# Products of two token stages dealt over the steps of a turn, and their banks and buffers released at other points

## The edit

The products of a turn are put on other steps: a list of (step, count) pairs for each product (`LIN`, `QUERY`, `UPDATE`, `OUT`, `ROUTER`, `NARROW`) tells how many of its matmuls a step issues, through the new function `dealt`. The first half of the linear and of the out product goes to `spare`, the second to the second bank of `wide`. The split of the linear's input into high and low parts is made one turn earlier, so the first stage has one more turn ahead. The query turn's steps move. `masked` gets a fourth buffer; a score bank is released by the mask (`least_ok`) instead of the exponential (`prob_ok`), and three score banks rotate across turns.

```diff
         val = sb("val", [TC, TJ, C])
-        masked = sb("masked", [P, 3, T])
+        masked = sb("masked", [P, 4, T])
         probs = sb("probs", [P, 4, T])
...
             w = Counts(eng)
-            for t in range(-2, B + 2):
+            for t in range(-3 if first else -2, B + 2):
                 body(t, w, live(t))
...
-        Q_TURN, Q_HI, Q_LO, Q_DONE = ((28, 2), (1, 1)), ((29, 2), (2, 1)), ((30, 2), (3, 1)), (9, 1)
+        Q_TURN, Q_HI, Q_LO, Q_DONE = ((30, 2), (2, 1)), ((31, 2), (3, 1)), ((0, 1), (4, 1)), (9, 1)
+
+        def dealt(steps, n):
+
+            done = 0
+            for step, count in steps:
+                if step == n:
+                    return done, done + count
+                done += count
+            return 0, 0
+
+        LIN = (((3, 3), (4, 4), (6, 4), (7, 4), (8, 3), (10, 4), (11, 2)),
+               ((12, 2), (14, 3), (15, 3), (16, 1), (18, 4), (19, 4), (20, 2), (22, 5)))
+        QUERY, UPDATE = ((23, 12), (24, 12)), ((26, 8), (27, 8), (28, 8))
+        OUT = (((3, 2), (4, 2), (6, 3), (7, 3), (10, 2)), ((11, 4), (12, 4), (14, 4)))
+        ROUTER, NARROW = ((19, 8), (20, 8), (22, 8)), ((20, 1), (22, 2), (23, 5), (24, 3), (26, 5), (27, 4), (28, 4))
...
                 if first and on(2):
-                    if on(1):
+                    sp.dma_start(xb[0:S, :], io["x"][t + 2]).then_inc(ld_x, 16)
+                if first and on(3):
+                    if on(2):
                         sp.wait_ge(xt_free, w.next(xt_free))
-                    sp.dma_start(xt[:], io["xT"][t + 2]).then_inc(ld_xt, 16)
-                    sp.dma_start(xb[0:S, :], io["x"][t + 2]).then_inc(ld_x, 16)
+                    sp.dma_start(xt[:], io["xT"][t + 3]).then_inc(ld_xt, 16)
                 if on(0):
...
                     load_queries(t, 1)
+                if on(1):
+                    store_queries(w, t + 1, 0)
                 if on(1):
...
                     add_bias(0)
-                    pool.wait_ge(x_hi_ok, w.next(x_hi_ok))
-                    p.tensor_tensor(x_lo[:], xt[:], x_hi[:].bitcast(F32), ALU.subtract).then_inc(split_x, 1)
-                    pool.drain().then_inc(xt_free, 1)
+                    add_bias(1)
                 if first and on(-2):
...
                 if first and on(2):
-                    add_bias(1)
                     root(w, 0)
...
                     residual(w, 0)
+                if first and on(3):
+                    pool.wait_ge(x_hi_ok, w.next(x_hi_ok))
+                    p.tensor_tensor(x_lo[:], xt[:], x_hi[:].bitcast(F32), ALU.subtract).then_inc(split_x, 1)
+                    pool.drain().then_inc(xt_free, 1)
...
-            def score(w, n):
+            def score(t, w, n):
                 u, gi = divmod(n, 4)
...
                     pe.wait_ge(ld_kq[gq], w.next(ld_kq[gq], 16 * 8))
-                pe.matmul(scores[0:S, n % 3, 0:TP], qrep[:, gq, r, gi, :], krep[:, 4 * gq + gi, :],
+                pe.matmul(scores[0:S, (NH * t + n) % 3, 0:TP], qrep[:, gq, r, gi, :], krep[:, 4 * gq + gi, :],
                           start=True, stop=True).then_inc(score_ok, 1)
...
                 if this if n >= 4 else last:
+                    pe.wait_ge(prob_ok, w.next(prob_ok))
                     turn((n - 4) % NH)
...
-            def head_scored(w, n, on):
-                if on(-1) and n < 2:
-                    pe.wait_ge(prob_ok, w.next(prob_ok, 2 - n))
+            def head_scored(t, w, n, on):
                 if on(0):
-                    if n >= 3:
-                        pe.wait_ge(prob_ok, w.next(prob_ok))
-                    score(w, n)
+                    if NH * t + n >= 3:
+                        pe.wait_ge(least_ok, NH * t + n - 2)
+                    score(t, w, n)
...
-            def linear(w, n, on):
-                if n in (17, 25) and on(2):
+            def linear(t, w, n, on):
+                if not on(2):
+                    return
+                if n in (14, 25):
                     pe.wait_ge(lin_read, w.next(lin_read))
-                if n == 11 and on(2):
+                if n == 3:
+                    if on(-2):
+                        pe.wait_ge(ra_ok, t - 1)
                     pe.wait_ge(split_x, w.next(split_x))
-                for h, n0 in ((0, 11), (1, 17)):
-                    if n0 <= n < n0 + 4 and on(2):
-                        i = 6 * (n - n0)
-                        mm = products(wide[0:S, 1, :], (x_hi, x_lo), (w0_hi, w0_lo), slice(512 * h, 512 * h + 512), KT, i, i + 6)
-                        if i == 18:
+                for h, bank in enumerate((spare, wide[:, 1, :])):
+                    i, j = dealt(LIN[h], n)
+                    if i < j:
+                        mm = products(bank[0:S, :], (x_hi, x_lo), (w0_hi, w0_lo), slice(512 * h, 512 * h + 512), KT, i, j)
+                        if j == 3 * KT:
                             mm.then_inc(lin_ok, 1)
...
                         tokens_turned(t, 1, spare)
-                    if n == 25:
+                    if n == 23:
                         pe.wait_ge(lo2_ok, w.next(lo2_ok))
-                        products(spare[0:BOT, UH:UH + S], (wq_hi, wq_lo), (tT_hi, tT_lo), slice(0, S), KT, 0, 3 * KT)
-                    if 26 <= n < 29:
-                        i = 8 * (n - 26)
-                        mm = products(spare[0:S, 0:UH], (tT_hi, tT_lo), (wu_hi, wu_lo), slice(0, UH), KT, i, i + 8)
-                        if n == 28:
+                    i, j = dealt(QUERY, n)
+                    if i < j:
+                        mm = products(spare[0:BOT, UH:UH + S], (wq_hi, wq_lo), (tT_hi, tT_lo), slice(0, S), KT, i, j)
+                        if j == 3 * KT:
+                            mm.then_inc(query_ok, 1)
+                    if n == 26:
+                        pe.wait_ge(qaug_ok, w.next(qaug_ok))
+                    i, j = dealt(UPDATE, n)
+                    if i < j:
+                        mm = products(spare[0:S, 0:UH], (tT_hi, tT_lo), (wu_hi, wu_lo), slice(0, UH), KT, i, j)
+                        if j == 3 * KT:
                             mm.then_inc(gate_h_ok, 1)
...
             def routed_ffn(t, w, n, on):
-                if on(-2):
-                    if n == 0:
+                if on(-1):
+                    if n == 31:
                         pe.wait_ge(gated_ok, w.next(gated_ok))
...
                         mm.then_inc(gatedT_ok, 1)
-                    if n == 4:
+                if on(-2):
+                    if n == 3:
                         pe.wait_ge(z_lo_ok, w.next(z_lo_ok))
-                    if 4 <= n < 8:
-                        i = 3 * (n - 4)
-                        mm = products(spare[0:S, :], (z_hi, z_lo), (b_hi, b_lo), slice(0, 512), 4, i, i + 3)
-                    if 11 <= n < 14:
-                        i = 4 * (n - 11)
-                        mm = products(wide[0:S, 1, :], (z_hi, z_lo), (b_hi, b_lo), slice(512, 1024), 4, i, i + 4)
-                    if n in (7, 13):
-                        mm.then_inc(out_ok, 1)
-                    if n in (16, 17):
-                        pe.wait_ge(out_read, w.next(out_read))
+                    for h, bank in enumerate((spare, wide[:, 1, :])):
+                        i, j = dealt(OUT[h], n)
+                        if i < j:
+                            mm = products(bank[0:S, :], (z_hi, z_lo), (b_hi, b_lo), slice(512 * h, 512 * h + 512), 4, i, j)
+                            if j == 12:
+                                mm.then_inc(out_ok, 1)
+                    if n == 16:
+                        pe.wait_ge(out_read, w.next(out_read, 2))
                 if on(-1):
...
                         pe.wait_ge(x2_ok, w.next(x2_ok))
-                        tokens_turned(t, 0, spare)
-                    if n == 17:
-                        tokens_turned(t, 1, wide[:, 1, :])
-                    if n == 21:
-                        pe.wait_ge(lo2_ok, w.next(lo2_ok, 2))
-                    if 21 <= n < 23:
-                        i = 12 * (n - 21)
-                        mm = products(wide[0:S, 1, 0:NE], (tT_hi, tT_lo), (r_hi, r_lo), slice(0, NE), KT, i, i + 12)
-                        if n == 22:
+                        tokens_turned(t, 0, wide[:, 1, :])
+                        tokens_turned(t, 1, spare)
+                    if n in (19, 20):
+                        pe.wait_ge(lo2_ok, w.next(lo2_ok))
+                    i, j = dealt(ROUTER, n)
+                    if i < j:
+                        mm = products(wide[0:S, 1, 0:NE], (tT_hi, tT_lo), (r_hi, r_lo), slice(0, NE), KT, i, j)
+                        if j == 3 * KT:
                             mm.then_inc(rscore_ok, 1)
-                    if 23 <= n < 29:
-                        i = 4 * (n - 23)
-                        mm = products(spare[0:S, :], (tT_hi, tT_lo), (a_hi, a_lo), slice(0, BN), KT, i, i + 4)
-                        if n == 28:
+                    i, j = dealt(NARROW, n)
+                    if i < j:
```

(68 more changed lines are left out.)

## The program it belongs to

```python
x = _layernorm(x + _L0_attn_ref(x, mask, weight, bias), axis=-1)   # block-masked linear, 1024 x 1024
x = _layernorm(x + _L0_xattn_ref(x, ctx, ctx, 0, mask), axis=-1)   # 32 heads, 375 context tokens
x = _layernorm(x + _L0_ffn_ref(x, ...), axis=-1)                   # query 64, top 8 of 256 slots, gate
x = _layernorm(x + _L1_attn_ref(x, weight_qkv, weight_proj), axis=-1)
x = _layernorm(x + _L1_xattn_ref(x, ctx, ctx, 0, mask), axis=-1)   # as in layer 0
x = _layernorm(x + _L1_ffn_ref(x, A_w, B_w, Wq_w, keys), axis=-1)  # narrow 512, top 16 of 64, out 1024

# cross attention, per batch
scores = jnp.einsum('bsgrd,btgd->bgrst', xq, xk) / math.sqrt(HEAD_DIM) + mask
probs = jax.nn.softmax(scores, axis=-1)
out = jnp.einsum('bgrst,btgd->bsgrd', probs, xv)
```

## The kernel as it stood

| what | value |
|---|---|
| time, median of 3 runs | 3636.1 us (3635.92 to 3639.44) |
| profiled execution, its own time | 3647.36 us |
| its span | 3645.2 us |
| mean granted clock of TensorE | 0.94 |
| PE busy | 3327.2 us, 91% |
| PEld (weight load) busy | 2692.9 us, 74% |
| DVE busy | 1845.4 us, 51% |
| ACT busy | 1328.4 us, 36% |
| POOL busy | 834.8 us, 23% |

### Profiler output for the unedited kernel

One profiled execution on the slowest core, in us unless ns is written; L12 is line 12 of the kernel. 1 busy time (PEld: TensorE's weight loads), 2 busy tenths in 40 slices (PEclk: granted clock), 3 DMA queues, 4 the chain that ended last, 5 costly groups with the idle time before them and its releaser, 6 DMA issues. The chain is left out here.

```text
span 3645.2 us, 63949 instructions
## 1 busy us (share of the span) xinstructions
PE 3327.2 (91%) x25336; PEld 2692.9 (74%) x25336; DVE 1845.4 (51%) x4739; ACT 1328.4 (36%) x3550; POOL 834.8 (23%) x729
## 2 busy tenths in 40 slices
PE   2899999999589999999999999999997699999997
PEld 2677777777468888878878888888885577777775
DVE  4567776777443334332433323333324577777775
ACT  1566666666321111111111111111112666666663
POOL 0122221221142233322234322333331000000000
PEclk9899999998689999999999999999998799999998
DMA  5755665655211122211143111111111754455441
GB/s 177 182 150 144 158 170 147 155 151 128 87 64 56 65 78 82 69 42 64 64 145 128 51 39 39 53 58 59 47 41 66 187 130 123 126 129 126 125 119 34
DMA packets 209437, 369.88 MB, mean 101 GB/s; under 512 B 27009, under 2 KB 160737, under 8 KB 209138
## 3 DMA queue, kind: packets, MB, share of 16 engines
q1 hardware_dynamic: 205392, 363.01, 35.9%
q10 hardware_dynamic: 3746, 2.79, 0.3%
HBM read 283.20 MB, written 82.52 MB: 100 GB/s over the span
## 5 line engine op out<-in xcount | busy, mean ns | idle before, releaser
L806 DVE CUSTOM_DVE_ANT_0 L_masked<-L_scores,L_nmask 112x375 f32<-112x375 f32 x1024 | 547.9, 542 | 281.5 <-PE L_scores L528 264.0
L722 ACT ACTIVATE L_probs<-L_masked,L_least 112x375 f32<-112x375 f32 x1024 | 623.2, 610 | 125.1 <-DVE L_least L806 120.7
L533 PE MATMUL L_turned<-L_ident,L_probs 112*125 112x112 f32 x3072 | 575.8, 299 | 34.6 <-DVE L_probsT L802 18.8
L533 PEld LDWEIGHTS L_turned<-L_ident,L_probs 112*125 112x125 f32 x3072 | 479.6, 202 | 149.2 <-issue 55.0
L1280 PE MATMUL sa_feat<-sa_x_hi,sa_w_hi 128*128 128x512 f32 (+1 forms) x1536 | 567.4, 369 | 1.8 <-DVE sa_x_lo L1528 1.8
L1280 PE MATMUL sa_feat<-sa_x_hi,sa_w_lo 128*128 128x512 f32 (+1 forms) x1536 | 560.6, 365 | 0.0
L1280 PE MATMUL sa_feat<-sa_x_lo,sa_w_hi 128*128 128x512 f32 (+1 forms) x1536 | 559.8, 364 | 0.0
L528 PE MATMUL L_scores<-L_krep,L_qrep 128*112 128x376 f32 x1024 | 442.2, 432 | 58.1 <-ACT L_probs L722 46.3
L717 ACT COPY L_probsT<-L_turned 125x336 f32<-125x336 f32 x672 | 291.9, 434 | 392.3 <-PE L_turned L533 390.3
L1329 PE MATMUL sa_ring<-sa_p_hi,sa_o_hi 128*128 128x512 f32 x896 | 387.4, 432 | 8.3 <-issue 8.3
L1570 DVE TENSOR_TENSOR sa_acc<-sa_acc,sa_ring 128x512 f32<-128x512 f32 x224 | 154.1, 688 | 414.1 <-PE sa_ring L1329 414.1
(11 more groups left out here) (298 smaller groups left out, 5220.4 us busy)
## 6 DMA issues: line engine op xcount, KB each, us to landing
L_qrep<-query_parts SPq DMA_DIRECT2D x256, 224.0 KB, 6.6
sa_raw<-in_wqkvU_dram SPq DMA_DIRECT2D x96, 512.0 KB, 3.7
L_krep<-ctx_parts SPq DMA_DIRECT2D x256, 188.0 KB, 4.7
sa_raw<-in_wprojU_dram SPq DMA_DIRECT2D x64, 512.0 KB, 3.7
query_parts<-L_qT_hi SPq DMA_DIRECT2D x64, 224.0 KB, 2.9
query_parts<-L_qT_lo SPq DMA_DIRECT2D x64, 224.0 KB, 3.7
L_xcur<-x SPq DMA_DIRECT2D x32, 448.0 KB, 4.2
L_val<-in_ctx_dram SPq DMA_DIRECT2D x64, 187.5 KB
```

The lines of the kernel that those rows point to most:

```text
L533: mm = pe.transpose(turned[0:TC, m % 2, S * j:S * j + S], probs[0:S, m % 4, TC * j:TC * j + TC], ident[0:S, 0:S])
L722: nc.scalar.activation(probs[0:S, e % 4, :], masked[0:S, e % 3, :], ACT.Exp, bias=least[0:S, e:e + 1], scale=-1.0, accum_out=rsum[0:S, e:e ...
L806: v.tensor_tensor_reduce(out=masked[0:S, n % 3, :], in0=scores[0:S, n % 3, 0:T], in1=nmask[0:S, :], scale=1.0, scalar=HUGE, op0=ALU.add, o ...
```

## Expected

TensorE was taken to pace both token stages, losing idle time and clock in steps without products: 116 plus 87 us, together 203 us. Half, about 100 us, was counted, giving 3536 us, range 3465 to 3605.

## On the chip

The edit saved 4.5% of the run time.

The changed kernel takes 3470.5 us (median of 4 runs, 3467.8 to 3474.4) against 3636.0 us: a ratio of 0.9546, 95% interval 0.953 to 0.9563, so 165.5 us less.

The account below looks back on a forecast made before the run.

Parts of the forecast that it names:

- the bound: Both token stages: idle time plus lost clock, 116 us over the first and 87 us over the second, together 203 us.
- The half itself: Both token stages: half of 203 us counted, about 100 us, since query and narrow products depend on the turn's own tokens.
- The way to be slower that was named: Both token stages: short waits everywhere, clock 0.87 not 0.92, 1445 us grow some 80 us, to 3716 us; chance slower 0.10.

## Review

### Why the prediction was right, and where its sum was short

**The cause.** The gain of 165.5 us comes from dealing the products over nearly all steps, with the bank order and the earlier input split that this needs. With the release of score banks undone and the dealing kept, the kernel takes 3474.5 us, 0.9545 of the time before; the whole change gives 0.9546. The release and the fourth buffer alone give 45 us (3595.5 us) and add nothing measurable on top of the dealing. What goes along with the dealing was not run by itself. The earlier split exists in the first stage alone, and the second gained as much (62 us in twelve turns, 61 in ten of the first), so it is not the cause there; what the other bank order and the moved query steps are worth is not shown.

**What held.** The prediction said that TensorE sets the pace of both token stages, that the loss sits in steps without products, as waits and as lost clock, and that the same matmuls in those steps would be done sooner. Ten turns of the first stage fell from 529.5 to 468.3 us with the granted clock from 0.92 to 1.00, twelve of the second from 572.7 to 510.7 us with 0.93 to 0.98. VectorE and ScalarE followed, at 83% and 73% of a 91 us stretch instead of 74% and 64%. The measured 3470.5 us lie inside the stated range of 3465 to 3605, but only just above its lower end.

**The step that failed is the bound: it left out waits and the start.** The prediction took TensorE's marked idle time plus lost clock, 116 us in the first stage and 87 in the second, as all there was, and counted half, about 100 us. Measured were 165.5. The half itself was not far off: in those ten and twelve turns idle time and lost clock make 155 us before, and at most 94 of them came back. Two things were missing.

First, waits that a busy row hides. The 22 turns saved 123 us. Time at the lower of the two clock levels (1.2 for 2.4 GHz) loses half of itself at most, so a stretch loses at most its length times 1 minus its mean granted clock. That came back to at most 0.08 x 529.5 = 42 us in the ten turns, and 0.07 x 572.7 - 0.02 x 510.7 = 30 us in the twelve. Idle time by the profile gave 14.9 and 6.7 us. Together that is at most 94 us of the 123; about 30 us or more were neither. They show in the starts of the matmuls. TensorE in the kernel before, in a stretch without products at full clock (start, duration, operation, idle time if any):

```profile
584.90 0.41 PE L528 MATMUL L_scores<-L_krep,L_qrep 128*112 128x376 f32 x1
585.15 0.48 PE L533 MATMUL L_turned<-L_ident,L_probs 112*125 112x112 f32 x3
585.75 0.42 PE L528 MATMUL L_scores<-L_krep,L_qrep 128*112 128x376 f32 x1
...
586.81 0.58 PE L533 MATMUL L_turned<-L_ident,L_probs 112*125 112x112 f32 x3
587.16 0.41 PE L528 MATMUL L_scores<-L_krep,L_qrep 128*112 128x376 f32 x1
587.87 0.58 PE L533 MATMUL L_turned<-L_ident,L_probs 112*125 112x112 f32 x3 [0.30 <-ACT L_probsT L717]
588.47 0.43 PE L528 MATMUL L_scores<-L_krep,L_qrep 128*112 128x376 f32 x1
```

and in the changed kernel, between products:

```profile
538.73 0.49 PE L550 MATMUL L_turned<-L_ident,L_probs 112*125 112x112 f32 x3
538.98 0.40 PE L545 MATMUL L_scores<-L_krep,L_qrep 128*112 128x376 f32 x1
539.22 0.39 PE L536 MATMUL L_wide<-L_w_hi,L_x_lo 128*112 128x512 f32 x1
```

The `turned` rows are the three transposes of a head's probabilities. A score starts 0.25 us after the transposes start when nothing holds either, or 0.35 us where the transposes' row is 0.58 us long (586.81 to 587.16). At 585.75 it came after 0.60 us, 0.35 too many, and only 0.12 of that lie outside the drawn durations. At 588.47 it came after 0.60 us, 0.25 too many, and the rows touch. At 587.87 the transposes came 0.71 us after the score, and 0.30 were called idle. The two late scores waited for exponentials: ScalarE's last row of one ends at 585.70 us, that of another at 588.42 (start, duration):

```profile
585.51 0.19 ACT L722 ACTIVATION_READ_ACCUMULATOR L_probs<-L_masked,L_least 112x1 f32 x1
588.22 0.20 ACT L722 ACTIVATION_READ_ACCUMULATOR L_probs<-L_masked,L_least 112x1 f32 x1
```

Some 0.2 us of each such wait count as busy, and a busy share of 92% hid them. Summed from the starts in the trace, where the clock was full in the 22 turns: scores came 57 us later behind the last of the three transposes than in the quickest such pairs, 34 of them marked idle, and transposes 26 us later behind a score, 14 of them marked. The unmarked rest is some 34 us. In the changed kernel both delays together are under 1 us. The Trainium skill, in the note that opens "Perfetto Trace Analysis", calls matmul busy time a bad metric of how near a kernel is to its limit, because matmuls are pipelined; this trace agrees, with 0.25 us of wait between two rows that touch.

Second, the start. The prediction counted the first stage from its first route product (the matmul that scores the slots) to its last and called the first turns thin, so it put the time before at nothing; the first route product itself came 19 us earlier, at 188.4 instead of 207.5 us. It came at 188.6 us with the dealing and not the release, and at 207.8 with the release alone.

**The clock's share.** Making each score of an empty step twice, useless work of 0.17 us each, raised the clock from 0.92 to 0.98 in the first stage and from 0.93 to 1.00 in the second, and took 3630.9 us, 0.9971 of the time before. In the second stage twelve turns fell by 24.9 us in spite of 204 added matmuls, so the clock's worth there is real. In the first, ten turns grew by 2.6 us with 200 added matmuls, some 34 us of work: about 31 us came back, from the clock and from waits that the work filled, which this run does not part. Made three times, the kernel took 3701.5 us. Dealing gets about the same clock (1.00 and 0.98) out of work that has to be done anyway, and covers the waits too. How much of the first stage's 61 us is clock was not measured by itself. It is at most 42 us; without the 15 us of idle time and the 16 us of hidden waits that went there, some 30 us are left for it, an estimate.

**The way to be slower that was named** did not come. It was that short waits spread over all steps and the clock falls everywhere, to 0.87. Short waits at new places are there: 7.6 us in 12 turns of the first stage for ScalarE's copy of the route product, and 14.3 us in 15 turns of the second for the sum that reads the out product's banks. But the clock stood at 1.00 and 0.98.

### What to carry to other kernels

Where one engine alternates between crowded steps and steps that only follow a chain of other engines, deal the crowded work over the empty steps before loosening single waits: here the dealing was worth 166 us, the looser waits 45 alone and nothing measurable on top. To size such a change, measure start-to-start distances of the same pair of matmuls in crowded and empty steps; a busy share of matmuls leaves short waits out. Useless work that holds the clock up is no substitute: 10 us at best.

### What the runs showed of the hardware

The granted clock also fell where no single wait of TensorE was long. In the twelve steady turns of the second stage of the kernel before, each fall came behind marked waits of at most 0.26 us. In the ten of the first stage each turn has a fall behind waits of at most 0.75 us, and every second turn one more behind a wait of 1.7 to 2.05 us. One of the first kind: the clock was 1.00 from 586.30 to 589.30 us and 0.62 from 589.30 to 592.30, and between 583 and 590 us two waits are marked, 0.30 us at 587.87 and 0.74 us at 589.63. One of the second stage, where 0.26 and 0.24 us were marked between 3147 and 3150 us (columns: stretch, its length, busy of TensorE, its weight loads, VectorE, ScalarE and GpSimd, granted clock, DMA share, GB/s):

```profile
3147.00:3150.00 3.00, 2.50 (x29) 2.01 (x32) 3.00 (x9) 2.60 (x9) 0.00 (x0) 1.00 1.09 222
3150.00:3153.00 3.00, 3.00 (x35) 2.66 (x24) 1.03 (x5) 1.24 (x3) 0.00 (x0) 0.51 0.64 187
3153.00:3156.00 3.00, 3.00 (x14) 2.75 (x14) 0.68 (x3) 1.00 (x3) 0.00 (x0) 0.50 0.02 5
```

There the slow clock fell on the crowded steps behind the thin ones (busy 3.00 of 3.00 us at 0.50), so products that follow a thin step paid for it. In the first stage it fell nearly always on the thin steps themselves:

```profile
592.30:596.90 4.60, 4.50 (x37) 3.84 (x38) 4.27 (x12) 3.05 (x11) 1.77 (x2) 0.50 1.02 305
```

The crowded steps from 596.90 to 626.00 us ran at 1.00. At the lower level a busy share says little of the work done: TensorE counts as busy for 4.50 of 4.60 us with 37 matmuls.
